# Eight turns of the first maxima inside the projection, and the join of the heads inside the attention's block

## The chip, the cores and the metric

The kernel runs on one core of a Trainium2 chip. The metric is the device time of one execution in microseconds (us); several executions are timed and their median is given. The engines are TensorE (PE, matmuls; PEld is its weight load), VectorE (DVE), ScalarE (ACT), GpSimd (POOL) and SyncE (SP), which issues nearly all DMAs here.

## The reference, cut to what matters

The reference is two transformer layers on x of shape (4, 1024, 128). The parts that the change touches are the two attentions of layer 1: 16 heads of 8 columns each, one with a bias by relative distance, one causal. Both are computed in float32.

```python
    q, k, v = (split(q), split(k), split(v))
    scores = jnp.einsum('bhqd,bhkd->bhqk', q, k)          # biased attention: * scale + bias by distance
    causal = jnp.tril(jnp.ones((s, s), bool))
    scores = jnp.where(causal, scores, neg)               # causal attention alone
    attn = jax.nn.softmax(scores, axis=-1)
    ctx = jnp.einsum('bhqk,bhkd->bhqd', attn, v)
    ctx = ctx.transpose(0, 2, 1, 3).reshape(b, s, D)
    hidden = resid + (ctx @ o_w + o_b)                    # biased attention: x + ga * (ctx @ Wo.T)
```

## The kernel before, in words

The program runs stage by stage: modulation and state-space sublayer, a first mixture of experts, the biased attention, a modulation and a norm, the causal attention, routing and experts. Each attention is `attend` and behind it `join_heads`, each a block of its own with a barrier at its end.

**Projection** (`projection`, run at the start of `attend`'s block). The 4096 tokens are eight chunks of 512 (NCH = 8), two to a batch. For each chunk TensorE computes q and k into banks 0 to 3 and the value rows into bank 4 or 5. ScalarE rounds q and k to a bf16 part (line 746), VectorE takes the remainder (line 780), ScalarE rounds that (line 751) and GpSimd subtracts once more (line 760), which gives three bf16 parts. VectorE adds the values' bias (line 786). SP stores the parts of a batch in six DMAs (line 708) to DRAM. ScalarE may write batch 2's parts only once batch 0's stores have landed, and batch 3's once batch 1's have. Behind batch 1's stores SP waits for batch 0's and issues the 12 loads of unit 0's operands (`load_operands`, line 809).

**Attention.** A unit is one batch and four heads, NU = 16 units. For every unit the largest score of each row is found first, in *turns* (`top_turn`): two matmuls (line 1129; in the causal attention a mask by four more, line 1139) into a slot of two banks, and a reduction on VectorE (line 1225). A unit has two halves of rows; behind each half's turns the maxima are transposed (line 1117), negated on VectorE (line 1222) and written by SP as a row of the operand (`largest`, line 1056), and with them the scores of that half can be computed (`score_pair`, line 1155). ScalarE takes exp (line 1261), GpSimd multiplies the tiles near the diagonal by their bias (line 1307) or cuts the causal ones (line 1297), and TensorE sums values (`value_turn`, line 1174). The slots of the turns are banks 0-1 and 2-3, the scores' banks 4 to 6, the sums' bank 7. Turn x waits for reduction x - 2.

The order of TensorE's work is fixed by hand: `plan` simulates the engines and gives, for each *step* (one `score_pair` and a part of a `value_turn`), the turns that follow it (`STEPS`). `BEFORE_FIRST` turns come ahead of the first step: 25 in the biased attention, 17 in the causal one. There are 32 steps and 34 turns to a unit in the biased attention, 20 and 26 in the causal one. In the biased attention 12 *flips* (line 1186, a matmul that reverses a piece of the bias table, copied back by ScalarE, line 1241) stand behind every second of the first 24 turns; the first score waits for all of them.

**Sums and join.** Each unit's sums of values, and of weights as a ninth row, go to DRAM (`store`, line 1063). In the last unit SP reads the weight sums of batches 0 to 2 back (`invert`, line 1077), waits for VectorE's reciprocal (line 1234), which stands behind VectorE's last turn, and writes them out (line 1080). `join_heads` does the same for batch 3, loads for each batch the numerators (line 1348) and the reciprocals spread over the eight columns of a head (line 1352), 512 KB each, multiplies them (batch 0 on VectorE, line 1373, the others on GpSimd, line 1388), multiplies by the output weights on TensorE (line 1399), adds the result to the residual on VectorE (line 1378) and takes the statistics of the next norm (`measure`, line 165).

## Time and profile before

| what | value |
|---|---|
| median of 3 executions | 2053.7 us (2053.7 to 2054.04) |
| the profiled execution | 2050.28 us, its span 2048.6 us |
| busy: PE, DVE, ACT, POOL | 81%, 75%, 57%, 41% of the span |
| biased attention: first projection matmul, first turn, first score, last sums copied | 479.1, 505.5, 534.4, 1172.0 us |
| biased join: first load to last statistics | 1175.0 to 1203.0 us |
| causal attention: the same four | 1240.2, 1266.9, 1282.8, 1722.8 us |
| causal join | 1726.5 to 1751.2 us |

Times in the trace are counted from the span's start. A row of the order in time gives its start, its duration (of several alike, from the first's start to the last's end), the engine, line, operation, what is written and read, the count, and in brackets how long the engine had been idle and what ended it. SPq is SP's queue of DMA issues; the duration is that of the issue, not of the transfer.

### The profile page before, as it was taken

How to read it: one execution, taken by the hardware profiler on the slowest of the kernel's cores; microseconds unless marked ns; L12 is line 12 of the kernel's file. 1: busy time of each engine (PE TensorE's matmuls, PEld its weight loads, DVE VectorE, ACT ScalarE, POOL GpSimd, SP SyncE). 2: the span in 40 equal slices, each digit the busy share in tenths (PEclk: the TensorE clock that was granted, in tenths of full speed). 3: DMA queues.
4: the chain of work that ended last, by engine and by line, in shares of the span. 5: the costliest groups of instructions: out<-in, count | busy, mean ns of one | idle time of the engine just before them, and what ended most of it. 6: DMA issues, size and time to landing. Idle time of an engine off the chain costs nothing. (4 is left out here: it accounts for less than half of the span.)

```text
span 2048.6 us, 42003 instructions
## 1 busy us (share of the span) xinstructions
PE 1669.4 (81%) x15556; PEld 801.0 (39%) x15556; DVE 1526.2 (75%) x2697; ACT 1175.5 (57%) x2162; POOL 845.5 (41%) x1066
## 2 busy tenths in 40 slices
PE   5799999997899999999999727799999895501992
PEld 2666666664233333332333224233333332400771
DVE  4768788876899999999999377688888883650224
ACT  2322222225699898998988714487777775300332
POOL 1100000006488878878778525121212121175454
PEclk8789999998999999999999857699999998655996
DMA  2186000004111001001110035111111113111444
GB/s 81 63 136 92 0 0 0 0 0 143 34 21 37 20 22 37 20 22 30 27 22 5 20 90 154 34 34 32 36 39 39 39 24 93 53 47 53 137 134 144
DMA packets 96026, 103.06 MB, mean 50 GB/s; under 512 B 28289, under 2 KB 62801, under 8 KB 95345
## 3 DMA queue, kind: packets, MB, share of 16 engines
q1 hardware_dynamic: 91760, 92.33, 18.9%
q0 software_dynamic: 4096, 8.43, 1.2%
q8 instruction: 112, 1.84, 0.4%
q14 instruction: 58, 0.47, 0.1%
HBM read 63.65 MB, written 36.80 MB: 49 GB/s over the span
## 5 line engine op out<-in xcount | busy, mean ns | idle before, releaser
L1225 DVE TENSOR_REDUCE ba_at_top<-ps 128x2 f32<-128x1024 f32 x512 | 588.6, 1217 | 19.2 <-PE ps L1129 17.4
L1261 ACT ACTIVATE ba_at_ring<-ps 128x512 f32<-128x512 f32 x1024 | 556.8, 597 | 65.0 <-PE ps L1155 51.4
L1307 POOL TENSOR_TENSOR ba_at_ring<-ba_at_ring,rb_near 128x256 f32<-128x256 f32 (+2 forms) x640 | 482.3, 783 | 148.8 <-ACT ba_at_ring L1261 142.7
L1225 DVE TENSOR_REDUCE ca_at_top<-ps 128x2 f32<-128x1024 f32 (+3 forms) x384 | 348.7, 954 | 72.5 <-PE ps L1139 35.1
L1261 ACT ACTIVATE ca_at_ring<-ps 128x512 f32<-128x512 f32 (+1 forms) x640 | 318.7, 553 | 103.5 <-PE ps L1155 101.6
L1155 PE MATMUL ps<-qop,kop 49*128 49x512 bf16 (+3 forms) x1792 | 321.3, 367 | 37.2 <-DMA qop<-ca_at_negm 9.2
L1174 PE MATMUL ps<-ba_at_ring,ba_at_low 128*32 128x256 f32 (+1 forms) x4864 | 329.6, 358 | 12.7 <-ACT ba_at_osb L1248 9.9
L1129 PE MATMUL ps<-kop,qop 48*128 48x512 bf16 (+3 forms) x1792 | 313.9, 366 | 27.4 <-DVE ca_at_top L1225 10.0
L1297 POOL TENSOR_SCALAR_AFFINE_SELECT ca_at_ring<-ca_at_ring 128x512 f32<-128x512 f32 x128 | 79.7, 634 | 363.8 <-ACT ca_at_ring L1261 363.7
L520 ACT ACTIVATE gm_sg<-ps,gm_bias 128x512 f32<-128x512 f32 x128 | 87.9, 687 | 235.5 <-PE ps L460 235.5
L1155 PEld LDWEIGHTS ps<-qop,kop 49*128 49x128 bf16 x1792 | 81.4, 93 | 353.6 <-ACT ba_at_ring L1261 187.8
L1174 PE MATMUL ps<-ca_at_ring,ca_at_low 128*32 128x256 f32 (+1 forms) x2816 | 193.2, 356 | 13.2 <-issue 8.2
L1174 PEld LDWEIGHTS ps<-ba_at_ring,ba_at_low 128*32 128x32 f32 x4864 | 103.7, 108 | 170.5 <-issue 106.3
L604 DVE SCALAR_TENSOR_TENSOR gm_y<-ps,gm_w,gm_y 128x128 f32 (+1 forms) x512 | 144.0, 344 | 31.0 <-DVE gm_bef L377 16.9
L466 PEld LDWEIGHTS ps<-gm_w,gm_hc 128*128 128x128 f32 x1024 | 134.5, 192 | 62.6 <-issue 48.0
L652 POOL TENSOR_TENSOR gm_gated<-gm_y,row 128x512 f32 x8 | 10.1, 1265 | 350.9 <-DVE gm_y L604 350.9
L1129 PEld LDWEIGHTS ps<-kop,qop 48*128 48x128 bf16 x1792 | 95.4, 94 | 127.0 <-issue 41.6
L466 PE MATMUL ps<-gm_w,gm_hc 128*128 128x128 f32 x1024 | 135.4, 275 | 0.7 <-DVE gm_hc L592 0.7
L459 PE MATMUL ps<-hT,gm_w 128*128 (+1 forms) x256 | 133.9, 605 | 0.0
L460 PE MATMUL ps<-hT,gm_w 128*128 (+1 forms) x256 | 132.5, 599 | 0.0
L592 DVE SCALAR_TENSOR_TENSOR gm_hc<-ps,gm_bias,gm_sg 128x512 f32<-128x512 f32 x128 | 95.6, 747 | 44.6 <-ACT gm_sg L520 44.0
L1765 POOL DMA_INDIRECT expert_rows_out<-ex_eo,ex_to x64 | 61.3, 957 | 76.2 <-DVE ex_eo L1914 61.3
(316 smaller groups left out, 1724.6 us busy)
## 6 DMA issues: line engine op xcount, KB each, us to landing
cs_fc<-in_fc_w SPq DMA_DIRECT2D x32, 256.0 KB, 2.7
qk_parts<-ba_at_ring SPq DMA_DIRECT2D x24, 256.0 KB, 3.6
qop<-qk_parts SPq DMA_DIRECT2D x64, 96.0 KB
kop<-qk_parts SPq DMA_DIRECT2D x64, 96.0 KB
qk_parts<-ca_at_ring SPq DMA_DIRECT2D x24, 256.0 KB, 3.8
ex_xi<-expert_rows_in SPq DMA_DIRECT2D x16, 258.0 KB, 3.1
expert_rows_in<-gm_zero SPq DMA_DIRECT2D x1, 4096.0 KB
expert_rows_out<-gm_zero SPq DMA_DIRECT2D x1, 4096.0 KB
```

The source lines that it names most:

```text
L459: nc.tensor.matmul(k.ps[:, A + e % 2, :], w1[:, e, :], k.hT[:, tok], start=True, stop=True)
L460: nc.tensor.matmul(k.ps[:, C + e % 2, :], w3[:, e, :], k.hT[:, tok], start=True, stop=True).then_inc(up, 1)
L466: ins = nc.tensor.matmul(k.ps[:, O + e % 2, j * P:(j + 1) * P], hc[:, e % 2, j * P:(j + 1) * P], w2[:, e, :], start=True, stop=True)
L520: nc.scalar.activation(sg[:, e % 2, :], k.ps[:, A + e % 2, :], ACT.Silu, bias=bias[:, 0, e:e + 1]).then_inc(silu, 1)
L592: nc.vector.scalar_tensor_tensor(hc[:, e % 2, :], k.ps[:, C + e % 2, :], bias[:, 1, e:e + 1], sg[:, e % 2, :], ALU.add, ALU.mult).then_inc ...
L604: ins = nc.vector.scalar_tensor_tensor(yt, k.ps[:, O + e % 2, j * P:(j + 1) * P], w[:, t, e], yt, ALU.mult, ALU.add)
L1129: ins = nc.tensor.matmul(k.ps[:, slot + s, 0:k1 - k0], qop[rows, g, pair, i * P:(i + 1) * P], kop[rows, g, pair, k0:k1], start=True, stop= ...
L1155: ins = nc.tensor.matmul(k.ps[:, B_BANK + bank_of(u, t + s), at:at + q1 - q0], kop[rows, g, pair, i * P:(i + 1) * P], qop[rows, g, pair, q ...
L1174: ins = nc.tensor.matmul(k.ps[32 * j:32 * j + 32, O_BANK, s0 - half * CH:s1 - half * CH], vs[:, u % 2, var, i, j, :], ring[:, ring_of(u, n ...
L1225: nc.vector.tensor_reduce(top[:, k0 // CH, half, :, pair, i % HB], k.ps[:, slot:slot + 2, 0:k1 - k0], AX.X, ALU.max).then_inc(a_read, 1)
L1261: nc.scalar.activation(ring[:, ring_of(u, n) * HG + t % HG, 0:width(n)], k.ps[:, B_BANK + bank_of(u, t), 0:width(n)], ACT.Exp).then_inc(ex ...
L1307: ins = nc.gpsimd.tensor_tensor(w, w, a.near[:, u % NG * HG + j, lo - (i - 1) * P:hi - (i - 1) * P], ALU.mult)
```

## The change

1. **Loads of unit 0**: SP issues them behind the stores of batch 0, and no more behind those of batch 1.
2. **Early turns**: the first eight turns of both attentions stand behind the chunks of the projection on TensorE and VectorE: turn 0 behind chunk 4, 1-2 behind 5, 3-4 behind 6, 5-7 behind 7. They all use banks 6 and 7, so each waits for the reduction of the one before it.
3. **Flips**: one behind each of turns 9 to 20.
4. **The join inside**: `join_heads` is gone. Numerators, spread sums and output weights are held in tiles that are free by then (`hT` and `qop`). SP loads sums and numerators of batches 0 to 2 in unit 13, writes the reciprocals and loads the spread ones in units 14 and 15; the reciprocal stands ahead of VectorE's first turn of unit 15. The join's matmuls of batches 0 to 2 (`join_turn`, 8 tiles each) follow three steps of the last unit (495, 499 and 504 of 512 in the biased attention, 305, 309 and 314 of 320 in the causal one); VectorE multiplies, adds to the residual and measures behind its last turn. Batch 3 follows at the end of the block: sums in, reciprocal, out, spread, multiply, matmuls, add, measure. GpSimd has no part in the join.

```diff
-            if b == 1:
+            if b == 0:
 
                 sp.wait_ge(stored[0], 6 * 16)
                 load_operands(sp, k, a, 0, 0)
...
             ins.then_inc(v_done, 1)
+            behind(i)
...
+    last_step = max(s for s in range(len(STEPS)) if STEPS[s])
+    JOIN_STEPS = [last_step + 4, last_step + 8, last_step + 13]
+
+    OUT_STEP = min(s for s in range(len(STEPS)) for x in STEPS[s] if ITEMS[x][0] == NU - 1) + 4
...
+        EARLY = {NCH - 4: (0,), NCH - 3: (1, 2), NCH - 2: (3, 4), NCH - 1: (5, 6, 7)}
+        NEARLY = 8
+
         def slot_of(x):
-            return A_BANK + 2 * (x % 2)
+            return 6 if x < NEARLY else A_BANK + 2 * (x % 2)
...
+                    if s == (NU - 3) * NQ_ + (LAG + 2) * NPAIR:
+                        sp.wait_ge(pv_done, (NU - 3) * NP_)
+                        for half in range(2):
+                            sp.wait_ge(stored[half], (NU - 3) * HG * 16)
+                        sp.dma_start(wo, m_wo.unsqueeze(1).broadcast_to([P, B, D])).then_inc(wo_in, 16)
+                        for b in range(B - 1):
+                            sums_in(b)
+                    if s == OUT_STEP:
+                        sp.wait_ge(inverted, 1)
+                        for b in range(B - 1):
+                            sums_out(b)
+                        spread(0)
+                        sp.wait_ge(pv_done, (NU - 2) * NP_)
+                        spread(1)
+                    if s == (NU - 1) * NQ_ + (LAG + 1) * NPAIR:
+                        sp.wait_ge(pv_done, (NU - 1) * NP_)
+                        spread(2)
...
                 for half in range(2):
                     sp.wait_ge(stored[half], NU * HG * 16)
-                sp.wait_ge(few_out, (B - 1) * 16)
+                sp.wait_ge(num_ready, B - 1)
+                sums_in(B - 1)
+                sp.wait_ge(inverted, 2)
+                sums_out(B - 1)
+                spread(B - 1)
...
                     if x >= 2:
-                        pe.wait_ge(a_read, x - 1)
+                        pe.wait_ge(a_read, x if x < NEARLY else x - 1)
+                    elif x == 1:
+                        pe.wait_ge(a_read, 1)
...
+                def join_turn(b):
+
+                    x = len(ITEMS) + b
+                    pe.wait_ge(num_ready, b + 1)
+                    pe.wait_ge(*((wo_in, 16) if a.causal else (wo_ready, 1)))
+                    pe.wait_ge(a_read, x - 1)
+                    for t in range(TB):
+                        ins = nc.tensor.matmul(k.ps[:, slot_of(x) + t // 4, (t % 4) * P:(t % 4 + 1) * P], num[:, b, t * P:(t + 1) * P],
+                                               wo[:, b, :], start=True, stop=True)
+                    ins.then_inc(a_filled, 1)
...
-                for x in range(BEFORE_FIRST):
+                first.tensor(pe, early_turns)
+                for x in range(NEARLY, BEFORE_FIRST):
                     top_turn(x)
-                    if x % 2 and x // 2 < FLIPS:
-                        flip(x // 2)
+                    if NEARLY < x <= NEARLY + FLIPS:
+                        flip(x - NEARLY - 1)
...
+                for x in range(NEARLY, len(ITEMS)):
+                    if x == first_of_last:
+                        dve.wait_ge(few_in, (B - 1) * 16)
+                        nc.vector.reciprocal(few, few).then_inc(inverted, 1)
+                    reduce_turn(x)
...
+                weigh_sums(0)
+                add_bias(0)
+                weigh_sums(1)
+                add_bias(1)
+                add_rows(0)
+                weigh_sums(2)
+                add_bias(2)
+                add_bias(3)
+                add_rows(1)
+                add_rows(2)
+                dve.wait_ge(few_in, B * 16)
+                nc.vector.reciprocal(few[:, 0, :], few[:, 0, :]).then_inc(inverted, 1)
+                weigh_sums(3)
+                add_rows(3)
```

## Rows read from the trace of the kernel before

**Rows 1.** The page's costliest groups: busy us, mean ns | idle before, releaser

```profile
L1225 DVE TENSOR_REDUCE ba_at_top<-ps 128x2 f32<-128x1024 f32 x512 | 588.6, 1217 | 19.2 <-PE ps L1129 17.4
L1261 ACT ACTIVATE ba_at_ring<-ps 128x512 f32<-128x512 f32 x1024 | 556.8, 597 | 65.0 <-PE ps L1155 51.4
```

**Rows 2.** Instructions in order of time, projection and first turns, biased attention

```profile
484.39 1.88 PE L725 MATMUL ps<-hT,ba_w 128*128 128x512 f32 x4
...
487.93 0.68 DVE L786 TENSOR_TENSOR ba_v<-ps,ba_vb 128x512 f32<-128x512 f32 x1
...
489.61 1.88 PE L725 MATMUL ps<-hT,ba_w 128*128 128x512 f32 x4
...
492.48 0.69 ACT L746 ACTIVATE ba_at_ring<-ps,ba_bias 128x512 bf16<-128x512 f32 x1 [2.14 <-DMA qk_parts<-ba_at_ring]
...
505.54 1.04 PE L1129 MATMUL ps<-kop,qop 48*128 48x512 bf16 x4 [4.29 <-DVE ba_v L786]
...
511.88 13.67 DVE L1225 TENSOR_REDUCE ba_at_top<-ps 128x2 f32<-128x1024 f32 x12 [0.36 <-PE ps L1129]
```

**Rows 3.** Order of time: a turn, a flip, and the first score of the biased attention

```profile
525.61 0.39 PE L1129 MATMUL ps<-kop,qop 48*128 48x512 bf16 x2 [0.40 <-DVE ba_at_top L1225]
...
525.93 1.12 PE L1186 MATMUL ps<-rb_near,cst 128*128 128x512 f32 x2
...
534.44 0.39 PE L1155 MATMUL ps<-qop,kop 49*128 49x512 bf16 x2 [0.35 <-ACT rb_near L1241]
```

**Rows 4.** SP's queue in order of time, the loads of unit 0, biased attention

```profile
496.66 1.34 SPq L809 DMA_DIRECT2D qop<-qk_parts  x3
...
500.24 1.06 SPq L809 DMA_DIRECT2D kop<-qk_parts  x3
```

**Rows 5.** Busy time by stretch: length, PE, PEld, DVE, ACT, POOL, PEclk, DMA, GB/s

```profile
504.00:508.00 4.00, 2.46 (x6) 0.66 (x6) 3.09 (x4) 1.44 (x3) 3.91 (x4) 0.57 1.03 369
...
1270.00:1274.00 4.00, 2.89 (x26) 1.25 (x22) 3.39 (x5) 0.00 (x0) 1.66 (x2) 0.50 0.90 320
```

**Rows 6.** Order of time, causal attention: chunk 4, unit 1's loads, row of maxima, first score

```profile
1250.75 1.88 PE L725 MATMUL ps<-hT,ca_w 128*128 128x512 f32 x4
...
1274.79 1.05 SPq L809 DMA_DIRECT2D qop<-qk_parts  x3
...
1279.17 2.58 SPq L1056 DMA_DIRECT2D qop<-ca_at_negm  x4
...
1282.81 0.60 PE L1155 MATMUL ps<-qop,kop 49*128 49x512 bf16 x2 [1.18 <-DMA qop<-ca_at_negm]
```

**Rows 7.** Order of time, last unit of the biased attention: last turn, reciprocal, score

```profile
1140.04 0.28 DVE L1222 TENSOR_SCALAR ba_at_negm<-ps 16x128 bf16<-16x128 f32 x1 [0.46 <-PE ps L1117]
1140.25 2.53 DVE L1234 RECIPROCAL ba_at_low<-ba_at_low 128x384 f32<-128x384 f32 x1
...
1148.35 0.61 PE L1155 MATMUL ps<-qop,kop 49*128 49x512 bf16 x2 [3.63 <-DMA qop<-ba_at_negm]
```

**Rows 8.** Order of time, both joins; then DMA issues: KB each, us to landing

```profile
1174.98 0.60 SPq L1354 DMA_DIRECT2D ba_jo_few<-head_sums  x1
...
1185.43 3.75 PE L1399 MATMUL ps<-ba_jo_wo,ba_jo_num 128*128 128x128 f32 x16 [14.14 <-DVE ba_jo_num L1373]
...
1201.36 1.64 DVE L165 BATCH_NORM_STATS2 stats<-x_tok 128x6 f32<-128x128 f32 x8
...
1726.46 0.56 SPq L1354 DMA_DIRECT2D ca_jo_few<-head_sums  x1
...
1749.57 1.64 DVE L165 BATCH_NORM_STATS2 stats<-cs_h 128x6 f32<-128x128 f32 x8
...
ba_jo_wo<-in_ba_wo SPq DMA_DIRECT2D x1, 256.0 KB, 2.9
ba_jo_few<-head_sums SPq DMA_DIRECT2D x1, 64.0 KB, 2.3
...
ba_jo_den<-head_sums SPq DMA_DIRECT2D x1, 512.0 KB, 7.3
```

More of the change, by code:

```diff
@@ L1208, in _, with reduce_turn @@
                             value_turn(NU - 1, n, part)
+                join_turn(B - 1)
             @block.vector
             def _(dve):
-                first.vector(dve)
-                for x, (u, half, t) in enumerate(ITEMS):
+                def reduce_turn(x):
+                    u, half, t = ITEMS[x]
                     b, g = where(u)
@@ new lines, in add_bias @@
+                def add_bias(b):
+                    if a.causal:
+                        rows = a.dst[:, b * TB:(b + 1) * TB, :]
+                        nc.vector.tensor_tensor(rows, rows, a.ob[:].broadcast_to([P, TB, D]), ALU.add).then_inc(ob_added, 1)
+                dve.wait_ge(wo_in, 16)
+                if not a.causal:
+                    nc.vector.tensor_tensor(wo, wo, k.row[:, 1, :, :], ALU.mult).then_inc(wo_ready, 1)
+                weigh_sums(0)
+                add_bias(0)
+                weigh_sums(1)
```

140 lines of the change are left out of this document (52 added, 88 removed).

## The prediction

> **What bounds the kernel now.** I read three views in this order: the busy times by engine and line, to find which engine paces the two attentions; then the instructions in order of time around the four places that the change touches (the start of each attention, the last unit of heads of each, the two joins); then the DMA queue's rows there. In the biased attention ScalarE's exponentials and VectorE's maxima carry almost the same load [rows 1]: 556.8 us of exponentials and 588.6 us of maxima in the 637 us between 534 and 1171. TensorE feeds both in a fixed order, so whatever delays the first score delays the end by as much; there is no slack later that takes it back. The same holds for the causal attention. So the time is a sum of four kinds of terms: when each attention's first score starts, what its last units cost, how long the join takes behind it, and the rest, which isn't touched.
>
> **The start of the biased attention.** Before, projection chunks follow each other every 2.61 us on TensorE (484.39 to 489.61 is two), and a chunk's value rows are kept 4.2 us after its first matmul (484.39 to 488.61) [rows 2]. The turns of maxima begin at 505.54, when all eight chunks are through, run two slots deep at 1.14 us a turn (12 in 13.67), and the ninth reduction begins at 511.88 + 4 x 1.14 = 516.4 [rows 2]. The first score comes at 534.44, 18.0 us later [rows 3].
>
> The change puts turn 0 behind chunk 4, turns 1-2 and 3-4 behind chunks 5 and 6, turns 5-7 behind chunk 7, all through one slot. Turn 0 waits for unit 0's operands. Their 12 loads now go out as soon as batch 0's stores have landed, but that is not before about 492.4: ScalarE, waiting for the same stores, is released at 492.48 [rows 2]. The 12 issues take 501.30 - 496.66 = 4.6 us [rows 4], and a transfer of 64 KB lands 2.3 us after its issue [rows 8], so turn 0 starts near 499. TensorE has ended chunk 4 at 492.2, and the three chunks behind it wait 6.7 us; before, chunk 5 ran at 492.2. That is **the new wait**: queued behind it on TensorE are chunks 5 to 7, behind those ScalarE's and GpSimd's parts of them, their stores, and the loads of unit 1.
>
> From chunk 5 (499.3) on a chunk costs: 4.2 us to its value rows, one reduction of 1.2 us, then the next turn on the one slot (its matmuls 0.4 us, waiting for that reduction), so 5.9 us instead of 2.61. The last one costs 4.2 + 1.2 + 2 x 1.7 = 8.9 us to the end of reduction 7 (a turn through one slot is 1.22 us and 0.45 us from matmul to reduction). So the ninth reduction begins at 499.3 + 5.9 + 5.9 + 8.9 = 520.0 if TensorE runs at 2.4 GHz. It may not: after the 4.3 us of idle time ahead of 505.54 the granted clock was 0.57 over the stretch from 504 to 508 [rows 5], that is 1.2 GHz for most of it. At that level a chunk's matmuls take 5.2 us, a step 8.0 and the last 10.9, and the ninth reduction begins at 526.2. I take one slow step and a bit: 522.5. Behind it all 12 flips of the bias fall on 12 consecutive turns; a turn and a flip are 0.32 us + 1.0 us = 1.35 us of TensorE (525.61, 525.93 and a flip of 1.12) [rows 3], more than VectorE's 1.14, so this stretch takes about 19.6 instead of 18.0 us. First score at 542.1, **+7.7**; between +5 (no slow clock) and +14 (slow throughout, flips included). With half a step more at the slow clock I take **+8.5**.
>
> **The start of the causal attention.** Same edit. Chunk 4 starts at 1250.75 and ends at 1253.4 [rows 6]; loads by the same steps land at 1260.4, chunk 5 at 1261.2. The early reductions are shorter (128 to 512 keys), so the steps are 5.6 and 5.95 us at 2.4 GHz, 7.5 and 8 at 1.2: chunk 7 starts between 1272.8 and 1276.7. Here the end isn't VectorE but SP: the last part of chunk 7 is subtracted 6.9 us after its start, its store has landed at 9.8, then unit 1's loads take SP 4.4 us (1274.79 to 1279.17), and from the first row of maxima issued to the first score it is 1282.81 - 1279.17 = 3.6 us [rows 6]. So first score = chunk 7 + 17.9 = 1290.7 to 1294.6, and up to 1296.6, against 1282.8: +7.9 to +13.8, I take **+9.5**.
>
> **Last units.** Biased. (a) The reciprocal of 2.53 us sat behind VectorE's last turn [rows 7]; now it stands inside the stream, just ahead of the turns that feed the next rows of maxima, and those go to SP only some 5 us before the score that reads them: +2 (0 to 2.5). (b) Before, SP waited for that reciprocal and issued the last rows of maxima late, and TensorE stood still for 3.63 us to 1148.35 [rows 7]; that wait goes. But the first join turn stands just there, 16 matmuls that took 3.75 us at 1.2 GHz [rows 8], so about 2.0 at 2.4; the score then comes at 1147.0, -1.3, and as TensorE isn't idle it keeps its clock, -1.5. (c) The second join turn comes where ScalarE is fed a pair of tiles each 1.09 us (2 x 556.8/1024) and TensorE has nothing spare: +2.0. The third falls on GpSimd's backlog of near tiles, which sets the end: 0. (d) 2 MB of loads (sums, numerators, output weights) go out ahead of the rows of maxima of unit 13: +1 (0 to 2). Sum **+2.2**, from -4 to +8. Causal: nothing is gained by (b), since its reciprocal didn't block SP ahead of the last rows of maxima; GpSimd has no backlog. So reciprocal +1.5, three join turns of 2.0 less 0.5 of slack, +5.5, loads +0.5: **+7.5**, from 0 to +11. VectorE's multiplications, bias adds and batch statistics for batches 0 to 2 stand behind its last turn, where it had nothing to do: 0. They must be ready when TensorE reaches the join turns: 0.7 + 1.25 us after the last turn at 1140.3 against 1144 for the first, so they are.
>
> **The tails.** Before, the biased join ran from 1174.98 to the end of the last statistics at 1203.0, 28.0 us; the causal one from 1726.46 to 1751.2, 24.7 us [rows 8]. What is left of it for batch 3: sums in 2.3, reciprocal 1.0, sums out 3.0, spread sums in 4.5, multiplication 1.25 on VectorE, 16 matmuls 3.75, add 1.4, statistics 1.7, issues 0.3: 19.2 us. The spread load is the term that no row shows alone: 512 KB landed in 7.3 us among seven others, 256 KB in 2.9 us [rows 8]; I take 4.5, near the second, because only the numerator goes with it. The Trainium skill (DMA: Bandwidth & Descriptors, section on the anatomy of one DMA) gives 2.0 us and 436 GB/s for a DMA by another path, by which an estimate is 3.2 us, and each tail would be 1.3 us shorter; no run here shows it yet. So -8.8 and -5.5, **-14.3** together; -17.5 with 2.9 us, -8.7 with 7.3.
>
> **The sum**: 8.5 + 9.5 + 2.2 + 7.5 - 14.3 = +13.4 us. The profiled execution took 2050.28 us, so 2063.7 there; the median of the runs shown is 3.4 us above it, so 2067, and I say **2066 us**.
>
> **Rivals.** (1) TensorE stays at 1.2 GHz through all early chunks: +14 and +13.8 for the starts, 2076 us. For it: in the causal attention's opening the granted clock was 0.50 with TensorE busy for 2.89 of 4 us [rows 5]. The Trainium skill (TensorE: Matmul & The Clock Gate, part 1) says that the array's default is the halved clock and only sustained activity lifts it; by that rule a TensorE that waits for a reduction in each step would not be lifted, and the estimate is this rival's. Against it: at 525.93, among closely packed turns, a flip took 1.12 us, its time at full speed [rows 3]. (2) **Faster**: the eight turns are hidden in VectorE's idle time during the projection, as 8 x 1.14 = 9.1 us of them vanish from the biased start, while the causal start stays where it is: -9.1 + 2.2 + 7.5 - 14.3 = -13.7, 2040 us. It decides for itself if the operands land before TensorE ends chunk 4, or, less strictly, if each first score comes less than (14.3 - 9.7)/2 = 2.3 us late. Against it: stores released at 492.48. (3) The join turns cost nothing, since TensorE is ahead of ScalarE: units -4 and 0 instead of +9.7, 2053 us, no change. Against it: the distance of two scores is exactly ScalarE's pair of tiles, with 0.1 us to spare. (4) The join doesn't do what it says inside the last unit: numerator or spread sums land late, TensorE waits at a join turn with the scores queued behind it, another 5 us in the two attentions: 2071 us.
>
> **Chances.** Forecast 0.52, (1) 0.13, (2) 0.12, (3) 0.15, (4) 0.08. The range takes the terms' bounds together with (1), (3) and (4) and leaves (2) out: 2048 to 2078. A measurement of this kernel tells about 0.2%, 4 us, from no change. Faster by more than that: (2) and the low corner of (3), 0.16; within: most of (3), 0.13; slower: 0.71.
>
> **What would show it.** In the profile after: TensorE idle for 6 to 7 us behind chunk 4 in both projections, ended by the loads; chunk steps of 6 to 8 us; first scores 8.5 and 9.5 us later; the next rows of maxima in the biased attention without the 3.63 us of idle time; fp32 matmuls of the join between scores, with ScalarE idle about 2 us behind each; 19 us from the last store's landing to the last statistics. I am wrong if the first scores come earlier, which would mean that the loads were released sooner than ScalarE was, or if the tails shrink by much more than 14 us.

## The result, and the profile after

Six executions of the changed kernel took 2073.19 us in the median (2068.3 to 2078.53), six of the kernel before beside them 2053.87 us (2051.05 to 2057.32): the ratio is 1.0095, 95% interval 1.0077 to 1.0112. The kernel is slower by 19 us. The profiled execution took 2070.87 us, its span is 2069.1 us, 20.5 us over the 2048.6 us of before. One execution of the version with early turns alone, further down, took 2180.33 us at a mean granted clock of 0.788 instead of 0.905 and is left out of its median and ratio.

Both traces are cut at the same events. A start runs from the first projection matmul to the first score, the units from there to the last copied sums, a tail from there to VectorE's first operation in the next block. In us:

| stage | before | after | difference | predicted |
|---|---|---|---|---|
| ahead of the biased attention | 479.1 | 476.0 | -3.1 | 0 |
| biased start | 55.3 | 68.2 | +12.9 | +8.5 |
| biased units | 637.5 | 641.4 | +3.9 | +2.2 |
| biased tail | 32.2 | 22.2 | -10.0 | -8.8 |
| between the attentions | 36.0 | 36.1 | +0.1 | 0 |
| causal start | 42.6 | 57.0 | +14.4 | +9.5 |
| causal units | 440.0 | 447.7 | +7.7 | +7.5 |
| causal tail | 28.7 | 22.0 | -6.7 | -5.5 |
| routing and experts | 297.1 | 298.5 | +1.4 | 0 |

The first and the last line aren't touched by the change; over the traces of this study they lie between 475.7 and 479.1, and between 297.0 and 299.6 us, so that much is scatter from one execution to the next. The two starts lose 27.3 us together (18 forecast) and the units 11.6 (9.7 forecast); the tails give 16.7 back (14.3 forecast). The surplus of the loss is in the starts.

**The biased start.** TensorE of the kernel after in order of time: start, duration, line, output and inputs, count, and in brackets its idle time and what ended it.

```profile
497.16 0.61 PE L1171 MATMUL ps<-kop,qop 48*128 48x512 bf16 x2 [7.85 <-DMA kop<-qk_parts]
497.70 3.78 PE L725 MATMUL ps<-hT,ba_w 128*128 128x512 f32 x4
...
504.86 0.61 PE L1171 MATMUL ps<-kop,qop 48*128 48x512 bf16 x2 [2.17 <-DVE ba_at_top L1286]
505.40 3.35 PE L725 MATMUL ps<-hT,ba_w 128*128 128x512 f32 x4
...
512.46 1.98 PE L725 MATMUL ps<-hT,ba_w 128*128 128x512 f32 x4
...
522.43 2.07 PE L1228 MATMUL ps<-rb_near,cst 128*128 128x512 f32 x2
...
544.20 0.38 PE L1197 MATMUL ps<-qop,kop 49*128 49x512 bf16 x2
```

Turn 0 (L1171) waits 7.85 us for the operands, and chunk 5 of the projection (L725 at 497.70) stands behind it. Its four matmuls then take 3.78 us where the same four took 1.88 us before [rows 2]. The next two chunks follow after 7.7 and 7.1 us, each behind a turn that waited for a reduction. Ten microseconds behind chunk 7 the first three flips (L1228) run slow as well, 2.07, 2.08 and 1.68 us; the fourth, at 529.45, takes 1.12. The clock says why. Busy time by stretch, columns as in [rows 5] (the last three are the granted clock, the DMA share and GB/s):

```profile
496.00:500.00 4.00, 2.84 (x5) 1.28 (x6) 1.23 (x1) 0.19 (x1) 0.00 (x0) 0.50 0.99 355
500.00:504.00 4.00, 2.70 (x12) 1.34 (x10) 2.52 (x4) 2.19 (x4) 2.32 (x2) 0.83 0.40 96
504.00:508.00 4.00, 3.14 (x5) 1.31 (x6) 1.94 (x2) 0.49 (x1) 0.00 (x0) 0.60 0.11 37
508.00:512.00 4.00, 1.97 (x12) 1.19 (x10) 3.23 (x4) 1.90 (x4) 2.31 (x2) 0.98 0.43 110
512.00:516.00 4.00, 3.52 (x16) 1.95 (x16) 2.54 (x3) 2.38 (x5) 1.10 (x1) 1.00 0.60 179
516.00:520.00 4.00, 0.53 (x4) 0.26 (x4) 3.15 (x4) 0.95 (x2) 3.85 (x5) 0.80 0.87 255
520.00:524.00 4.00, 3.02 (x8) 0.77 (x6) 3.48 (x3) 0.00 (x0) 4.00 (x1) 0.50 0.49 151
524.00:528.00 4.00, 4.00 (x8) 1.19 (x8) 1.60 (x3) 1.17 (x2) 2.45 (x4) 0.50 0.62 147
```

The granted clock is 0.50 (1.2 GHz) behind the 7.85 us of idle time. It is partly back between the first two chunks (0.83), falls again under the second (0.60, 3.35 us), and is at 0.98 and 1.00 (2.4 GHz) for the third. It falls a third time, to 0.50, around a stretch in which TensorE was busy for 0.53 of 4 us: the three turns through one slot. That fall lies on turns and on the first three flips.

The loads themselves left early, at 489.25, and SP's queue gives their issue and what came behind it:

```profile
489.25 1.09 SPq L811 DMA_DIRECT2D qop<-qk_parts  x3
...
492.57 1.05 SPq L811 DMA_DIRECT2D kop<-qk_parts  x3
493.66 3.76 SPq L708 DMA_DIRECT2D qk_parts<-ba_at_ring  x6
```

The last issue ends at 493.62, turn 0 starts at 497.16, 3.5 us later and 3.9 us after that issue began. It is the smallest of the twelve loads, 32 KB. The DMA share is 0.81 from 492 to 496 and 0.99 from 496 to 500.

**The causal start** is the same picture, TensorE in order of time:

```profile
1265.26 0.29 PE L1171 MATMUL ps<-kop,qop 48*128 48x128 bf16 x2 [8.19 <-DMA kop<-qk_parts]
1265.69 3.78 PE L725 MATMUL ps<-hT,ca_w 128*128 128x512 f32 x4
...
1272.70 3.68 PE L725 MATMUL ps<-hT,ca_w 128*128 128x512 f32 x4
...
1280.20 3.36 PE L725 MATMUL ps<-hT,ca_w 128*128 128x512 f32 x4
...
1300.85 0.61 PE L1197 MATMUL ps<-qop,kop 49*128 49x512 bf16 x2 [4.00 <-DMA qop<-ca_at_negm]
```

Here the three early chunks take 3.78, 3.68 and 3.36 us against 1.88 at 2.4 GHz, so they run at 1.2 GHz for all or most of their time. They stand 7.0 and 7.5 us apart, and the first score comes 20.65 us behind chunk 7.

**The last units.** A join turn, and ScalarE's work on the score behind it (L1197, at 1160.12), biased attention:

```profile
1157.57 2.05 PE L1238 MATMUL ps<-qop,hT 128*128 128x128 f32 x16
...
1160.56 4.33 ACT L1371 ACTIVATE ba_at_ring<-ps 128x512 f32<-128x512 f32 x8 [1.79 <-PE ps L1197]
```

The join turn takes 2.05 us, and ScalarE stands still for 1.79 us before it gets its score. The 3.63 us of idle TensorE in [rows 7] are gone.

**The tails.** VectorE's multiplication of batch 3, behind the load of its spread sums (issued at 1193.88), biased attention:

```profile
1198.55 1.23 DVE L1308 TENSOR_TENSOR hT<-hT,qop 128x1024 f32<-128x1024 f32 x1 [7.12 <-DMA qop<-head_sums]
```

and the DMA issues, KB each and us to landing, which answer to [rows 8], where 512 KB landed in 7.3 us among seven others:

```profile
qop<-head_sums SPq DMA_DIRECT2D x6, 512.0 KB, 4.9
```

The 4.9 us are a median of six; batch 3's own load landed 4.58 us after its issue (4.66 in the causal attention), and the multiplication began 4.67 us after it. From the issue of batch 3's sums (1188.16) to the end of the last statistics (1206.55) it is 18.4 us, and as much in the causal attention.

### The profile page after: what moved, and what is told of

Same layout as the page of the kernel before. It is cut to its first block and busy times, and to the rows that moved or that the text cites. A ratio compares the mean times of both kernels' runs of the same rounds, so it can differ in the third digit from the quotient of the medians.

```text
span 2069.1 us, 41994 instructions
## 1 busy us (share of the span) xinstructions
PE 1672.4 (81%) x15555; PEld 801.0 (39%) x15556; DVE 1534.5 (74%) x2698; ACT 1176.9 (57%) x2162; POOL 835.8 (40%) x1060
## 5 line engine op out<-in xcount | busy, mean ns | idle before, releaser
L1286 DVE TENSOR_REDUCE ba_at_top<-ps 128x2 f32<-128x1024 f32 x512 | 589.8, 1218 | 30.2 <-PE ps L1171 28.3
L1171 PE MATMUL ps<-kop,qop 48*128 48x512 bf16 (+3 forms) x1792 | 314.0, 366 | 46.6 <-DMA kop<-qk_parts 16.0
L1197 PE MATMUL ps<-qop,kop 49*128 49x512 bf16 (+3 forms) x1792 | 321.4, 367 | 34.0 <-DMA qop<-ca_at_negm 10.8
L1197 PEld LDWEIGHTS ps<-qop,kop 49*128 49x128 bf16 x1792 | 81.5, 93 | 350.6 <-ACT ba_at_ring L1371 186.0
L1216 PE MATMUL ps<-ca_at_ring,ca_at_low 128*32 128x256 f32 (+1 forms) x2816 | 193.5, 356 | 12.9 <-issue 8.1
L1171 PEld LDWEIGHTS ps<-kop,qop 48*128 48x128 bf16 x1792 | 95.2, 94 | 145.1 <-issue 45.6
```

Of the source, the lines that this page charges most:

```text
L1171: ins = nc.tensor.matmul(k.ps[:, slot + s, 0:k1 - k0], qop[rows, g, pair, i * P:(i + 1) * P], kop[rows, g, pair, k0:k1], start=True, stop= ...
L1197: ins = nc.tensor.matmul(k.ps[:, B_BANK + bank_of(u, t + s), at:at + q1 - q0], kop[rows, g, pair, i * P:(i + 1) * P], qop[rows, g, pair, q ...
L1216: ins = nc.tensor.matmul(k.ps[32 * j:32 * j + 32, O_BANK, s0 - half * CH:s1 - half * CH], vs[:, u % 2, var, i, j, :], ring[:, ring_of(u, n ...
L1286: nc.vector.tensor_reduce(top[:, k0 // CH, half, :, pair, i % HB], k.ps[:, slot:slot + 2, 0:k1 - k0], AX.X, ALU.max).then_inc(a_read, 1)
```

## The experiments

All versions are built from the kernel before or after; ratios are to the kernel before on the same chip, with their 95% intervals. The stages of their traces, in us, cut as above:

| kernel | time (ratio) | biased start | units | tail | causal start | units | tail |
|---|---|---|---|---|---|---|---|
| before | | 55.3 | 637.5 | 32.2 | 42.6 | 440.0 | 28.7 |
| after | 1.0095 | 68.2 | 641.4 | 22.2 | 57.0 | 447.7 | 22.0 |
| join alone | 0.9978 | 55.4 | 642.6 | 22.2 | 44.6 | 447.6 | 22.3 |
| early turns alone | 1.0114 | 68.9 | 635.6 | 31.6 | 53.8 | 438.3 | 33.1 |
| early loads alone | 1.0029 | 59.7 | 637.3 | 32.8 | 46.3 | 438.6 | 30.1 |
| after, TensorE kept busy | 1.0057 | 66.8 | 641.4 | 22.1 | 55.2 | 448.0 | 22.1 |
| after, turns a chunk later | 1.0065 | 69.9 | 642.5 | 22.3 | 51.2 | 448.4 | 21.9 |
| before, flips moved | 1.0015 | 59.1 | 637.3 | 31.9 | 43.3 | 439.6 | 33.0 |
| join alone, its turns behind | 0.9928 | 56.8 | 638.3 | 22.4 | 43.6 | 444.7 | 23.2 |
| and the reciprocal behind | 0.9893 | 55.7 | 638.3 | 21.9 | 43.5 | 438.1 | 22.2 |
| and small multiplications | 0.9877 | 56.3 | 633.4 | 22.0 | 43.2 | 440.1 | 23.4 |
| and multiplications later | 0.9877 | 55.8 | 640.6 | 22.1 | 43.9 | 441.7 | 21.9 |
| and multiplications last | 0.9871 | 55.5 | 634.2 | 22.1 | 43.1 | 439.2 | 22.9 |

The last three rows each change the row "and the reciprocal behind", not one another. The same stage varies between traces in which nothing in it was edited: causal units 438.3 to 440.0, biased start 55.3 to 56.8, causal start 42.6 to 44.6, causal tail 28.7 to 33.1. A difference below 2 us in one stage of one trace says nothing by itself, and in the causal tail of a separate join none below 4 us does.

**The join alone.** The kernel after, with the loads and the turns as before:

```diff
-            if b == 0:
+            if b == 1:
...
-        EARLY = {NCH - 4: (0,), NCH - 3: (1, 2), NCH - 2: (3, 4), NCH - 1: (5, 6, 7)}
-        NEARLY = 8
+        EARLY = {}
+        NEARLY = 0
```

> The changed kernel with its projections as before: loads of unit 0 behind batch 1's stores, no early turns, flips behind every second turn. Theory: the loss lies in the two starts (in the trace after, 12.8 and 14.5 us from first projection matmul to first score), the last units cost 3.8 and 7.8 us, the tails give 10.0 and 7.5 us back. So this kernel is 6 us faster than the kernel before, about 2048 us, first scores 55.4 and 42.6 us after the projections' start. Rival: the join's loads and turns inside the attention are the loss; then it is no faster than before, 2054 us or more.

2049.03 us, ratio 0.9978 (0.9955 to 1.0001), so 4.5 us below the 2055.2 us of before by the ratio. The interval just reaches no change. The prediction's terms for this half were +2.2, +7.5 and -14.3, together -4.6. That it comes so close is luck in part: in the trace the units gave +12.7 where the terms are +9.7, and the tails -16.4 where the term is -14.3.

**The early turns alone.** The kernel before with the loads of unit 0 moved, the eight turns inside the projection and the flips behind them; the join untouched:

```diff
-            if b == 1:
+            if b == 0:
...
+            behind(i)
...
+        EARLY = {NCH - 4: (0,), NCH - 3: (1, 2), NCH - 2: (3, 4), NCH - 1: (5, 6, 7)}
```

> The kernel before with the other half of the change alone: early loads of unit 0, eight early turns, flips behind turns 9 to 20; the join is a block of its own. Theory: slower than before by the two starts, +27 us, about 2081 us, and slower than the changed kernel by 6. Rival (the join is the loss): within 4 us of before. The two halves should add up to the change.

2079.68 us, 1.0114 (1.0091 to 1.0137), +23.4 us by the ratio where the prediction's terms were +18. The two halves add up: -4.5 + 23.4 = +18.9 us, the whole is +19. The intervals of the two are about 5 us wide each, and within them nothing shows that the halves act on each other, so each is explained by itself below. The causal start is 53.8 us here against 57.0 in the kernel after, with the same text there: chunks 6 and 7 took 1.98 us each in this trace, 3.68 and 3.36 in that one. So the clock of these steps differs from one trace to another.

**The early loads alone.** Of the early turns only the first line of that diff, on the kernel before.

> The kernel before with the loads of unit 0 issued behind batch 0's stores, and nothing else. Theory: batch 1's stores go out 4.4 us later, ScalarE waits for them at chunk 6, so each first score comes some 4 us later, +8 us in all, about 2062 us. Rival: the queue has room, the loads' place costs nothing, 2054 us; then all of the starts' loss lies in the turns.

2062.35 us, 1.0029 (1.0016 to 1.0042): +6 us, with no turn moved. ScalarE at chunk 6 of the biased attention:

```profile
503.21 0.69 ACT L746 ACTIVATE ba_at_ring<-ps,ba_bias 128x512 bf16<-128x512 f32 x1 [6.63 <-DMA qk_parts<-ba_at_ring]
```

ScalarE may write batch 3's parts only once batch 1's stores have landed, and those are now issued behind 12 loads. Moving the loads costs 4.4 and 3.7 us in the two starts, before any turn waits for them; the 3.7 is less sure, as a causal start that nobody edited was up to 2.0 us longer than that of before. In the trace of the kernel after this wait doesn't show: ScalarE's long waits at chunks 5 to 7 (8.20, 4.81 and 3.64 us in the biased attention, 8.08, 4.07 and 4.70 in the causal one) all end with TensorE, none with a store.

**TensorE kept busy.** The kernel after, with eight matmuls of no use ahead of turn 0, so that TensorE isn't idle while it waits for the operands:

```diff
                 def early_turns(i):
+                    for _ in range(8 if i == NCH - 4 else 0):
+                        nc.tensor.matmul(k.ps[:, 6, :], a.w[:, 0, :], k.hT[:, 0:CH], start=True, stop=True)
                     for x in EARLY.get(i, ()):
```

> The changed kernel with eight more fp32 matmuls of 512 columns (7.5 us of work for nobody, into the bank of the early turns) ahead of turn 0 in each projection, where TensorE waits for the loads. Theory: TensorE keeps 2.4 GHz for chunk 5, its step falls from 7.7 to about 5.9 us, and part of the rest too: each start 3 to 6 us shorter, about 2064 us. Rival: the steps are set by the order of waits between TensorE, ScalarE and VectorE and the clock matters little: 0 to 2 us.

2067.49 us, 1.0057 (1.0038 to 1.0077). The two starts are 1.4 and 1.8 us shorter than in the kernel after, so the 3 to 6 us expected of each were missed; the ratio alone would allow more, 8 us, but its interval meets that of the kernel after at 1.0077. TensorE in order of time:

```profile
498.39 0.39 PE L1171 MATMUL ps<-kop,qop 48*128 48x512 bf16 x2 [1.03 <-DMA kop<-qk_parts]
498.71 1.98 PE L725 MATMUL ps<-hT,ba_w 128*128 128x512 f32 x4
...
510.57 1.98 PE L725 MATMUL ps<-hT,ba_w 128*128 128x512 f32 x4
...
520.75 2.07 PE L1228 MATMUL ps<-rb_near,cst 128*128 128x512 f32 x2
```

and its busy time and clock around the fall:

```profile
508.00:512.00 4.00, 1.75 (x6) 0.84 (x7) 3.33 (x4) 0.36 (x2) 1.34 (x2) 1.00 0.87 250
512.00:516.00 4.00, 1.77 (x12) 1.11 (x10) 3.20 (x4) 3.06 (x6) 2.99 (x3) 1.00 0.52 144
516.00:520.00 4.00, 1.63 (x6) 0.39 (x6) 2.43 (x4) 0.00 (x0) 3.85 (x3) 0.53 0.88 261
```

At 2.4 GHz the chunks stand 5.93 us apart, the 5.9 of the prediction; so the steps of 7.7 and 7.1 us after are that step plus the halved clock. But of the 2.9 us thus won by the first flip only 1.4 are left at the first score: the clock falls behind the last chunk all the same, after two stretches in which TensorE was busy for 1.75 and 1.77 of 4 us, and the first flip takes 2.07 us again. In the causal attention the third chunk is slow too, 3.34 us. The serial turns let the clock fall by themselves; the idle time ahead of them only adds to it.

**The turns a chunk later.** The kernel after with two turns behind chunk 6 and six behind chunk 7, when the operands have long landed:

```diff
-        EARLY = {NCH - 4: (0,), NCH - 3: (1, 2), NCH - 2: (3, 4), NCH - 1: (5, 6, 7)}
+        EARLY = {NCH - 2: (0, 1), NCH - 1: (2, 3, 4, 5, 6, 7)}
```

> The changed kernel with its eight early turns two behind chunk 6 and six behind chunk 7, the early loads kept. Theory: the loads have landed by then, so the 7.9 us of idle time behind chunk 4 go; chunk 6 waits instead for batch 1's stores as with the loads alone, and the six turns through one slot take 6 x 1.75. Starts of about 65 and 51 us instead of 68.2 and 57.0, 2065 us. Rival: what costs is the one slot and the clock, not the wait for the loads: no better than the changed kernel, 2073.

2068.27 us, 1.0065 (1.0045 to 1.0086). The causal start gains 5.8 us. The biased one, expected at 65, is 69.9, 1.7 longer. TensorE, biased:

```profile
500.01 0.39 PE L1171 MATMUL ps<-kop,qop 48*128 48x512 bf16 x2 [1.48 <-DMA kop<-qk_parts]
508.28 0.61 PE L1171 MATMUL ps<-kop,qop 48*128 48x512 bf16 x2 [7.88 <-DVE ba_at_top L1286]
508.82 3.78 PE L725 MATMUL ps<-hT,ba_w 128*128 128x512 f32 x4
```

The wait for the operands is 1.5 instead of 7.9 us, but one turn on, TensorE waits 7.9 us for VectorE. VectorE's reduction stands behind its work on chunk 6, that waits for ScalarE, and ScalarE for the stores of batch 1, as in the version with early loads alone. The wait has moved, with its length and with the clock's fall behind it. The causal attention has a wait of 7.02 us for VectorE too, and gains all the same.

**The flips moved.** The kernel before, with a flip behind each of turns 9 to 20 instead of behind every second of the first 24:

```diff
-                    if x % 2 and x // 2 < FLIPS:
-                        flip(x // 2)
+                    if 8 < x <= 8 + FLIPS:
+                        flip(x - 9)
```

> The kernel before with nothing changed but the flips: one behind each of turns 9 to 20 instead of one behind every second turn. Theory: a turn and a flip take 1.35 us of TensorE against 1.14 us of VectorE, so the biased attention's first score comes 1.5 us later (55.3 to 56.8 us from the projection's start), plus up to 2 if TensorE, not filled by flips between the first turns, stays at 1.2 GHz longer. Rival: no difference, ScalarE's wait for the stores hides it.

2056.2 us, 1.0015 (0.9999 to 1.0032), which doesn't tell it from the kernel before; in its one trace the biased start is 3.8 us longer. Its stretches, this version first and the kernel before under it:

```profile
508.00:512.00 4.00, 2.21 (x8) 0.40 (x6) 4.00 (x4) 0.00 (x0) 3.94 (x3) 0.50 0.58 209
512.00:516.00 4.00, 3.18 (x8) 0.80 (x8) 3.54 (x4) 0.00 (x0) 1.11 (x2) 0.50 0.62 144
516.00:520.00 4.00, 4.00 (x11) 1.06 (x10) 2.44 (x2) 1.33 (x3) 0.00 (x0) 0.73 0.33 53
```

```profile
508.00:512.00 4.00, 4.00 (x12) 0.97 (x11) 3.02 (x4) 0.00 (x0) 3.94 (x1) 0.58 0.99 326
512.00:516.00 4.00, 3.12 (x12) 0.93 (x10) 4.00 (x4) 1.69 (x4) 2.97 (x4) 1.00 0.42 122
```

Before, the flips among the first turns filled TensorE (4.00 of 4 us) and its clock was back at 1.00 by 512. Without them it is busy for 2.21 of 4 us, the clock stays at 0.50 until 516, and the first two flips take 2.07 and 1.92 us, the later ones 1.12. So in this trace the flips cost 3.8 us by their place alone. In the kernel after, the stretch from the ninth reduction (the second of the three from 520.52, so 521.7) to the first score is 22.5 us against 18.0 before: 4.5 us more. In the version with the flips moved the same stretch is 21.6 us, 3.6 more. The forecast had counted 1.6 of that (19.6 instead of 18.0).

**The join turns behind the attention.** From here on the join alone is changed further. The three join turns leave the steps and stand behind the last step, 48 matmuls in a row. On VectorE the reciprocal of batch 3 now stands between the additions:

```diff
-                            if u * NQ_ + n * NPAIR + pair in JOIN_STEPS:
-                                join_turn(JOIN_STEPS.index(u * NQ_ + n * NPAIR + pair))
...
-                join_turn(B - 1)
+                for b in range(B):
+                    join_turn(b)
```

> The join alone (projections as before) with all four join turns behind the last values instead of three of them between the last unit's scores; on VectorE the reciprocal of batch 3 stands between the additions of batches 0 and 1. Theory: a join turn between scores starves ScalarE for about 2 us, so the attentions (642.6 and 447.6 us from first score to last copy with the join inside) become 3 to 4 and 5 to 6 us shorter, and the tails stay at 22 us, since the turns fit into the 15 us in which TensorE waits for batch 3's sums; they may even keep its clock up and take 1.5 us off the last 16 matmuls. About 2040 us. Rival: ScalarE's wait comes from the loads and the reciprocal, the turns are free where they stand: no change against the join alone, 2049.

2040.7 us, 0.9928 (0.9904 to 0.9952). The units shrink by 4.3 and 2.9 us against the join alone, and the tails stay at 22.4 and 23.2: the 5.62 us of matmuls lie beside the round trip of batch 3's sums through DRAM, where TensorE has nothing else. Of the 4.3 us, 1.8 lie ahead of VectorE's last reduction (607.6 instead of 609.4 us behind the first score), where nothing was edited; 2.5 us lie behind it. The hope that the turns would keep the clock up for the last 16 matmuls failed: they still take 3.78 us.

**The reciprocal behind as well.** Also the reciprocal of batches 0 to 2 goes back behind VectorE's last turn, and with it, on SP's queue, the sums out and the spread loads that wait for it:

```diff
-    OUT_STEP = min(s for s in range(len(STEPS)) for x in STEPS[s] if ITEMS[x][0] == NU - 1) + 4
+    OUT_STEP = last_step + 1
...
-                    if s == (NU - 1) * NQ_ + (LAG + 1) * NPAIR:
+                    if s == OUT_STEP + 6:
...
-                    if x == first_of_last:
-                        dve.wait_ge(few_in, (B - 1) * 16)
-                        nc.vector.reciprocal(few, few).then_inc(inverted, 1)
                     reduce_turn(x)
+                dve.wait_ge(few_in, (B - 1) * 16)
+                nc.vector.reciprocal(few, few).then_inc(inverted, 1)
```

> As the last, and the reciprocal of batches 0 to 2 back behind VectorE's last turn, with SP waiting for it only behind the last rows of maxima. Theory: the 2.53 us in VectorE's stream cost +2 and +1.5 us in the two attentions as predicted, so 3 to 4 us less than the kernel before it. Rival: VectorE has slack there, 0 to 1 us.

2032.43 us, 0.9893 (0.9864 to 0.9922). The waits that end in a row of maxima, us in total, times and the longest, first of the version with the reciprocal in the stream, then of this one:

```profile
PEld ps L1157 <- DVE ba_at_top L1283: 18.1, 29, 2.3
...
PEld ps L1157 <- DVE ca_at_top L1283: 13.5, 32, 2.6
```

```profile
PEld ps L1157 <- DVE ba_at_top L1283: 16.4, 29, 0.7
...
PEld ps L1157 <- DVE ca_at_top L1283: 11.2, 32, 1.7
```

The reciprocal and SP's issues moved together, so the two aren't told apart. In the causal attention the units fall by 6.6 us, 5.0 of them ahead of VectorE's last reduction (413.6 instead of 418.6 us behind the first score). The wait that went is only some 2.5 us long. The rest is the clock behind it, in the version with the reciprocal in the stream:

```profile
1664.00:1668.00 4.00, 3.28 (x43) 1.37 (x43) 3.05 (x5) 2.23 (x5) 1.23 (x2) 0.70 0.00 1
1668.00:1672.00 4.00, 4.00 (x40) 1.77 (x36) 1.53 (x3) 1.61 (x4) 1.04 (x2) 0.50 0.31 72
```

It fell from 1.00 to 0.70 and 0.50, and 16 matmuls that take 0.64 us took 1.08; without the reciprocal it stays at 1.00. In the biased attention the units stay at 638.3: 2.1 us are won ahead of the last reduction (605.5 instead of 607.6) and 2.1 lost behind it (32.8 instead of 30.7). A clash lies there: VectorE, GpSimd and TensorE of this version, biased, last unit.

```profile
1149.80 2.00 DVE L1304 TENSOR_TENSOR hT<-hT 128x1024 f32<-128x1024 f32 x1 [7.26 <-DMA hT<-head_sums]
1151.93 3.75 DVE L1304 TENSOR_TENSOR hT<-hT,qop 128x1024 f32<-128x1024 f32 x2
...
1149.72 8.72 POOL L1410 TENSOR_TENSOR ba_at_ring<-ba_at_ring,rb_near 128x384 f32<-128x384 f32 x6 [2.58 <-ACT ba_at_ring L1364]
...
1156.68 1.08 PE L1214 MATMUL ps<-ba_at_ring,ba_at_low 128*32 128x128 f32 x16 [3.26 <-POOL ba_at_ring L1410]
```

The multiplications take 2.00, 1.82 and 1.91 us instead of 1.21. Of GpSimd's six tiles three take 1.98 us instead of 1.00, and TensorE waits 3.26 us for GpSimd. The version with the reciprocal in the stream had such a clash too, of another form, so it wasn't new:

```profile
1143.29 8.67 POOL L1411 TENSOR_TENSOR ba_at_ring<-ba_at_ring,rb_near 128x256 f32<-128x256 f32 x12 [2.06 <-ACT ba_at_ring L1365]
```

One 128x256 tile in this row took 3.31 us instead of 0.73, beside three multiplications back to back which kept their 1.20. The next three versions ask whether the two engines slow each other.

**Small multiplications.** VectorE multiplies 8 instead of 1024 columns of batches 0 to 2 in the biased attention. This version leaves the normalisation of the other columns out; it only answers a question of time:

```diff
-                    nc.vector.tensor_tensor(num[:, b, :], num[:, b, :], den[b], ALU.mult).then_inc(num_ready, 1)
+                    c = 8 if b < B - 1 and not a.causal else None
+                    nc.vector.tensor_tensor(num[:, b, :c], num[:, b, :c], den[b][:, :c], ALU.mult).then_inc(num_ready, 1)
```

> The version with join turns and reciprocal behind the last turn, and in the biased attention VectorE multiplies only 8 of the 1024 columns of batches 0 to 2 by the reciprocals (this leaves the normalisation of these rows out). In that version three multiplications took 5.9 us in a row instead of 3 x 1.21, GpSimd's six near tiles beside them took 8.72 us, and TensorE then stood still for 3.26 us on GpSimd; the biased stretch from first score to last sums copied stayed at 638.3 us where the causal one fell from 444.7 to 438.1. Theory A (VectorE's multiplications and GpSimd's tiles slow each other): the six tiles take about 5 us, TensorE's wait of 3.26 us shrinks to under 1 us and the stretch falls to 635 to 636.5 us; time 2 to 3 us lower. Theory B (GpSimd's backlog is there anyway, the multiplications only show it): tiles as slow as before, stretch 638 +- 0.7 us, time the same.

2030.34 us, 0.9877 (0.9847 to 0.9906), two executions only. The biased units are 633.4 us, 4.9 less, of which 4.6 lie behind the last reduction (28.2 instead of 32.8); 635 to 636.5 were expected. GpSimd's four tiles of the same shape and the wait on them:

```profile
1149.90 3.86 POOL L1411 TENSOR_TENSOR ba_at_ring<-ba_at_ring,rb_near 128x384 f32<-128x384 f32 x4 [2.60 <-ACT ba_at_ring L1365]
...
1153.91 0.64 PE L1214 MATMUL ps<-ba_at_ring,ba_at_low 128*32 128x128 f32 x16 [0.32 <-POOL ba_at_ring L1411]
```

0.97 us a tile, and a wait of 0.32 us. The multiplications were the cause.

**Multiplications held back**, first until GpSimd has all but two groups of near tiles behind it:

```diff
+                if not a.causal:
+                    dve.wait_ge(scaled, NU * len(NEARS) - 2)
                 for b in range(B - 1):
                     weigh_sums(b)
```

> The version with join turns and reciprocal behind the last turn, with VectorE's multiplications of batches 0 to 2 in the biased attention held back until GpSimd has done all but its last two groups of near tiles (about 10 us later). Theory A (the two engines slow each other): the six tiles of GpSimd take about 5 us, no wait of 3 us on GpSimd, stretch 635 to 637 us, and the tail stays at 22 us as the multiplications still end before the join turns need them: 2 us under the version without this, ratio to the kernel before 0.988. Theory B (the backlog is GpSimd's own): stretch 638 us or more, ratio 0.989 to 0.990.

2029.55 us, 0.9877 (0.9854 to 0.99). Its profiled execution took 2037.7 us, the longest of its five. The biased units, expected at 635 to 637 us, are 640.6, but 3.5 us of that lie ahead of the last reduction (609.0 instead of 605.5), where the programs are the same; behind it 31.5 us are left of 32.8. The rows show where the clash went:

```profile
1161.79 7.92 POOL L1412 TENSOR_TENSOR ba_at_ring<-ba_at_ring,rb_near 128x256 f32<-128x256 f32 x8 [0.68 <-ACT ba_at_ring L1366]
...
1162.28 3.42 DVE L1304 TENSOR_TENSOR hT<-hT,qop 128x1024 f32<-128x1024 f32 x2
```

It fell on the last eight tiles instead, 7.92 us: three of them took 1.17, 1.70 and 1.70 us instead of 0.73, and the multiplications 1.23, 1.76 and 1.75. Then with `NU * len(NEARS)`, behind GpSimd's last tile:

> The version with join turns and reciprocal behind the last turn, and in the biased attention VectorE's multiplications of batches 0 to 2 held back until GpSimd has done its last near tile (about 1 us before TensorE reaches the join turns). If the two engines slow each other, and only where they run at once: GpSimd's last tiles take 5.5 us for eight, TensorE's waits on GpSimd are under 2 us, the stretch to the last sums copied is 633 to 635 us, and the tail grows by 0 to 2 us over 22, as the join turns then wait for the multiplications: the time is 3 us (0.15%) under the version without this. If the gain of the last run (stretch 633.4 us) came from anything else than the overlap, the stretch is 637 us or more.

```profile
1160.16 5.54 POOL L1412 TENSOR_TENSOR ba_at_ring<-ba_at_ring,rb_near 128x256 f32<-128x256 f32 x8 [0.67 <-ACT ba_at_ring L1366]
...
1166.88 2.35 DVE L1304 TENSOR_TENSOR hT<-hT,qop 128x1024 f32<-128x1024 f32 x2
```

The eight tiles take 5.54 us, two multiplications 2.35 us, the biased units 634.2 us (28.3 instead of 32.8 behind the last reduction), and the tail stays at 22.1: the join turns run as the multiplications deliver. 2029.48 us, 0.9871 (0.9845 to 0.9897), the fastest version of the study; by the ratios 2.2% under the kernel after. That it beats the one without the wait (0.9893) isn't shown by the times, whose intervals overlap; the 4 us in the biased units are seen in one trace, and the one with small multiplications agrees.

## Why the prediction was right, and where its terms were off

The time was forecast at 2066 us, range 2048 to 2078, slower with 0.71; it is 2073. The mechanism held in each part: TensorE idle behind chunk 4 and released by the loads, steps of 6 to 8 us, late first scores, join turns that ScalarE feels, tails of 19 us and less. Against the profiled execution the sum was +13.4 and the spans differ by 20.5 us. That it isn't further off is luck in part: the starts came out 9.3 us over the forecast, while the tails gave 2.4 us more back and the stretch ahead of the biased attention was 3.1 us shorter by scatter. By step:

1. **Landing of the loads (mis-sized).** The step took 4.6 us of issues and 2.3 us to landing, idle time 6.7 us. The issues took 4.4. The 2.3 us were those of a load in a quiet tail, counted from the start of its issue; here turn 0 began 3.9 us after the start of the last issue, with the DMA engines at a share of 0.81 to 0.99, and TensorE waited 7.85 and 8.19 us. About 1.2 to 1.5 us in each start.
2. **Clock of the early chunks (mis-sized).** The step took "one slow step and a bit". Slow were two of three in the biased and all three in the causal attention; the bounds of 5.9 and 8.0 us held (5.93 measured at 2.4 GHz, 7.7 and 7.1 in the kernel after). By the projection's start the ninth reduction came at 45.7 us (forecast 43.4); in the causal attention chunk 7 came at 36.45 (forecast 32.6 to 36.5), at rival (1)'s end.
3. **Flips (the largest miss).** The step gave 19.6 instead of 18.0 us from the ninth reduction to the first score; measured were 22.5. It counted flips at full speed, since at 525.93 one had taken 1.12 us [rows 3]. That row was taken after the flips themselves had filled TensorE; the moved flips come behind turns that leave it idle. The flips moved alone cost 3.8 us in one trace, of which the step had counted 1.6.
4. **Chunk 7 to first score, causal.** 17.9 forecast, 20.65 measured: from chunk 7 to unit 1's loads 12.4 us instead of 9.8. About 1.2 us of it is the slow clock, as GpSimd's last subtraction ends 8.05 us behind the chunk's start (forecast 6.9); the landing of the last store took the rest, 4.3 instead of 2.9 us.
5. **Units.** Forecast +2.2 and +7.5, measured +3.9 and +7.7, but the parts differ, so the agreement of the causal term is luck.
   - Biased: the join turns were put at 4.0 us (two of 2.0, the third hidden) and cost 2.5, read behind VectorE's last reduction. The reciprocal in the stream was put at +2 and cost 2.1. The row of maxima's stall that went and the loads were put at -3.8, and a clash of VectorE's multiplications with GpSimd at nothing. Behind the last reduction it is 33.1 us in the join alone, 30.7 without the join turns and 28.3 without the clash as well: the clash costs about 2.4.
   - Causal: the join turns were put at 5.5 and cost 2.9 between one pair of traces. The reciprocal was put at 1.5 and cost 5.0 ahead of the last reduction, the clock's fall included: the four traces without it reach that reduction after 413.0 to 414.4 us, those with it after 417.7 to 419.1.
   - Rival (3), join turns for nothing, is refuted by the 1.79 us of idle ScalarE. Rival (4) too: no join turn of batches 0 to 2 has more than 0.23 us of idle time ahead of it.
6. **Tails.** Forecast -14.3, measured -16.7. The spread load landed in 4.58 us, taken at 4.5; sums out in 2.4 instead of 3.0. Of the surplus little is sure: the causal tail of the kernel before was 28.7 us in this trace and 30.1 to 33.1 in others. The Trainium skill (DMA: Bandwidth & Descriptors, section on the anatomy of one DMA) gives figures for another path, by which the estimate was 3.2 us for those 512 KB; the measurement is 4.58 and 4.66, so they were too low here, by 1.4 to 1.5 us.

Rival (1), 2076 us, was nearer than the forecast, and in the starts it is what came rather than the forecast: +13.8 against +14.4 in the causal and +14 against +12.9 in the biased attention. Five of six early chunks were slow, and its price for the flips, 22.2 us to the first score, met the 22.5. The Trainium skill (TensorE: Matmul & The Clock Gate, part 1), by which only sustained activity lifts the clock, agrees with the rows in part: the clock was 0.50 behind the wait of 7.85 us and 0.60 in the stretch of one of 2.17 us, but 0.98 and 1.00 behind the next one of 2.17 us. Rival (2), turns hidden in the projection, fell as forecast: VectorE's idle time there is real, but the turns are chained by one slot and by the operands, and in the versions with early loads alone and with turns a chunk later by ScalarE's wait for stores.

Three things are open. How much of the 4.4 us that early loads cost is still paid in the kernel after isn't known: its ScalarE waits end with TensorE, and no run had early turns with late loads. The single slot was never changed by itself, so its share isn't measured. And the reciprocal was moved only together with SP's issues.

## What to carry to other kernels

Before work is moved into an engine's idle time, follow the chain of what it needs: an early turn in a fixed order makes everything behind it wait for its operands, and a load moved ahead of stores delays whoever waits for those stores. Cost the matmuls that follow a long wait (7.9 us here) at 1.2 GHz, those of a later phase too if serial work stands between. A short wait can cost more than its own length: a reciprocal of 2.53 us in VectorE's stream made TensorE wait some 2.5 us, and cost 5, since the clock fell behind it. The join's gain was in the tail, and rose by the ratios from 4.5 us, an interval that reaches zero, to 22 us once neither its matmuls nor its reciprocal stood in the attention's paced stream: work that can lie beside a DRAM round trip belongs there.

## What the runs showed of the hardware

- VectorE and GpSimd, both on elementwise float32 work in SBUF, slowed each other. The 128x1024 multiplications took 1.82 to 2.00 us instead of 1.21, and three of six 128x384 tiles 1.98 instead of 1.00; each engine was back at its own time where the other was idle. The cost can fall on one of them alone: one tile took 3.31 instead of 0.73 us beside three back-to-back multiplications that kept their 1.20. With both in turn, GpSimd's last eight tiles took 7.92 instead of 5.54 us, and two of three multiplications 1.76 and 1.75 instead of 1.22. The Trainium skill (SBUF — State Buffer, section SBUF: two separate sides) says that the two engines share a pair of ports, which one of them holds for a whole instruction where VectorE's has two inputs in SBUF and GpSimd's reads SBUF, while the other blocks; these rows agree. By it the multiplications, a cost of zero in the prediction, shouldn't have been free beside GpSimd. They weren't in the kernel after: they took 1.21, 1.21 and 1.37 us, but a tile of GpSimd beside them 2.17 instead of 0.73 (at 1155.11) and another 1.36 instead of 0.45 (at 1162.80).
- The granted clock fell from 1.00 to 0.53 while TensorE, kept busy ahead of turn 0, was at work for 1.75, 1.77 and 1.63 of 4 us in turn. No wait in that time was longer than 2.41 us, so it fell without a long stall. In the causal attention it fell from 1.00 to 0.50 behind a single wait of some 2.5 us.
- A 64 KB load landed 2.3 us after its issue began in the quiet tail. The last of twelve operand loads, 32 KB, was used 3.9 us after its issue began, at a DMA share of 0.81 to 0.99.
